# A gated projection and a recurrence on one core: the first block of x in three transfers, maxima summed later, the last step added in rows

## The chip, the cores and the metric

One NeuronCore of a Trainium2 chip runs the whole kernel. The metric is the device time of one execution in microseconds. Engines are named as in the profile: PE is TensorE, DVE is VectorE, ACT is ScalarE, POOL is GpSimd, SP is SyncE. SP and ACT also issue transfers, each on a queue of its own (q1 is SP's, q10 is ACT's). "f32" and "f16" are 4-byte and 2-byte floats.

## The reference

x has 32 sequences of 512 steps with 512 features. All arithmetic is f32.

```python
scale = 1 / sqrt(512);  ys = cond * scale
d   = rsqrt(einsum('bi,io->bo', ys*ys, W0*W0) + 1e-8)
y   = einsum('bsi,io->bso', x * ys[:, None, :], W0) * d[:, None, :]
x1  = x + y
xw  = einsum('ntd,dh->nth', x1, Wx) + b
h_t = tanh(xw_t + h_{t-1} @ Wh)          # 512 steps one after the other, h_0 = cond
out = x1 + h
```

## The kernel before

The 512 steps are cut into 32 blocks of 16 (`STEPS`), and a block is a window of the main loop. For 128 features at a time (`NC` = 4 groups) the 32 sequences and 16 steps of a block lie as 512 columns. Everything is ordered by semaphores that are written out by hand; each engine runs its own list in order, so a wait at the head of a list holds all that stands behind it.

**The main loop.** In window n, PE does one recurrent product per step (`chain`, L878: 32 passes of 128 columns) and fills the time in between with `PASSES` = 6 product tiles for the blocks ahead: y of block n+1 (three f16 products for one f32 product), xw of block n+1 and the first quarter of y of block n+2. ACT takes tanh in two halves (`h_done`), DVE turns each half of h (`h_turned`), PE goes on. DVE copies the next step's xw into the accumulator ahead of time (`seed`, L584).

**The start**, up to the first recurrent product, is a list of its own, and it is what the change touches.
- SP loads x of block 0 in two halves of 8 steps (`x_half`, L254 to L258, four transfers for each, one for each group of 32 partitions), then the bias, x of block 1 (L263), Wx (L266), Wh (L269) and x of blocks 2 and 3. ACT's queue loads cond and W0 (L293 to L295) beside it.
- PE first multiplies zeros (L949 to L951: 12 rounds of four 512-column products). It then waits for W0 and multiplies block 0's x directly in f32: `first_y(half, c, k)`, one tile of 256 columns for each of 4x4 (c, k), `dem_products` (the denominator d) behind the first four tiles, two small products that mark the accumulators z, `w_sum(0, 2)` (the sum of the maxima that give W0's power of two), the second half of `first_y`, `top_sum(1)` (the same for x of block 1), then xw of block 0 in f32 (`xw_chunks(0)`, 16 parts of 512 columns in the order of `XW_PARTS`, L842). Between part 12 and part 13 stands `w_sum(2, 3)` (L978), which needs the maxima of Wx. Last comes the first quarter of y of block 1 (`y_chunk(1, 0)`, 12 tiles in f16). Three banks take four quarters of xw: the fourth, parts 13 to 16, waits until ACT has emptied the first (`XW_FREE`, `xwb_done`).
- DVE (L729 to L798) turns x (`turn_x`), scales it (`scale_x0`), takes the maxima of W0 (`top_w0`), finishes d, scales y (`scale_y`), takes the maximum of x of block 1 (`max_block`, `top_fold`, `top_spread`, `top_done`), turns x of block 1, reads the summed maximum (`top_hold`, `top_power`, `x1_up_of`, `ys_scale`), makes the low halves of W0 (`low_w0`, L720), turns the bias (L782), takes the maxima of Wx (`top_wx`), turns xw (`turn_xwb`, L573) with the power of Wx in between (`w_held`, `w_power`, `w_up`), and seeds the first step.
- ACT waits for the turned bias (L367) and then makes the f16 halves of block 1 (`xs_high`) and adds the bias to xw (`add_bias`, L332). `add_bias(0, 2)` waits for `turn_xwb(0, 0)` and `add_bias(0, 3)` for `turn_xwb(0, 1)`, since there are two buffers.
- POOL adds x to y (`sum_x1`), then scales x of block 1 and takes its low halves.

**The end.** After the last tanh DVE turns both halves of h (L626), adds x1 to h in turned form (`sum_step` into `o_last`), turns the sum into rows (L803), and ACT issues the last store (L386). The other steps of the last quarter are stored by SP and ACT a little earlier (`turn_last`, L600; L284, L383).

Of the kernel before, what the change touches and what calls it, by code (L numbers as in the profile page):

```python
# [9 lines left out]
ALU = mybir.AluOpType  # L10
# [3 lines left out]
G = 32  # L14
NJ = 4
# [3 lines left out]
NQ = STEPS // QT  # L19
HALF = STEPS // 2  # L20
PARTS = 2
PC = NC // PARTS
# [21 lines left out]
def build(nc, x, cond, w0, wx, wh, bias, out):  # L44
# [13 lines left out]
    with ExitStack() as ctx:  # L58
        def sb(name, shape, dt=F32):
            return ctx.enter_context(nc.sbuf_tensor(name, shape, dt))  # L60
# [4 lines left out]
        def sem(name):  # L65
            return ctx.enter_context(nc.semaphore(name))
# [58 lines left out]
        o_t = sb("o_t", [128, 2, QT * 128])  # L125
        o_last = sb("o_last", [128, 128])
        o_r = sb("o_r", [128, NQ, QT, 128])
# [44 lines left out]
        xs0_done = sem("xs0_done")  # L172
        x_half = [sem(f"x_half{i}") for i in range(2)]
        xs_scaled = sem("xs_scaled")
# [49 lines left out]
        def _(sp):  # L224
# [28 lines left out]

            for half in range(2):  # L254
                at = HALF * half
                for j in range(NJ):
                    sp.dma_start(x_in[G * j:G * j + G, 0, at:at + HALF],
                                 x_rows[j][:, at:at + HALF, :]).then_inc(x_half[half], DMA)  # L258
            sp.wait_ge(bias_clear, 1)
            sp.dma_start(bias_r[0:128:G, :], bias.rearrange("(j c) -> j c", j=NJ)).then_inc(bias_in, DMA)  # L260

            sp.wait_ge(x_half[0], NJ * DMA)
            load(1)  # L263
            sp.wait_ge(x_half[1], NJ * DMA)
            for j in range(NJ):
# [206 lines left out]
        def _(dve):  # L472
            def turn_x(m, q):
                if m == 0:
                    if q % 2 == 0:
                        dve.wait_ge(x_half[q // 2], NJ * DMA)
                elif q == 0:
                    wait_loaded(dve, m)
                    after(dve, x1_done, NC * (m - 1))
                nc.vector.transpose(  # L480
                    x_t[:, m % 2, :, QT * q:QT * q + QT, :].rearrange("p c t b -> p t c b"),
                    x_in[:, m % NX, QT * q:QT * q + QT, :]).then_inc(x_turned, 1)
# [117 lines left out]
            def turn_last(m):  # L600
                dve.wait_ge(o_turned, NQ * m + 2)
                sum_step(m, STEPS - 2, o_t[:, 1, (QT - 2) * 128:(QT - 1) * 128])
                dve.wait_ge(o_summed, NQ * m + NQ)
                dve.wait_ge(o_last_step, 1)
                dve.wait_ge(o_stored[NQ - 1], NJ * DMA * m)
                nc.vector.transpose(o_r[:, NQ - 1, 0:QT - 1].rearrange("p t c -> p (t c)"),
                                    o_t[:, 1, 0:(QT - 1) * 128]).then_inc(o_turned, 1)

            def window(n):
                far, ahead, nxt = n + 3, n + 2, n + 1  # L610
                for t in range(STEPS):
# [10 lines left out]
                    if t % QT == 0:  # L622
                        after(dve, o_summed, NQ * n + t // QT + 1 - NQ)
                    for part in range(PARTS):
                        dve.wait_ge(h_done, PARTS * (STEPS * n + t) + part + 1)
                        nc.vector.transpose(h_t[:, t, PC * part:PC * part + PC].rearrange("p c b -> p (c b)"),  # L626
                                            h_r[:, t % 2, PW * part:PW * part + PW]).then_inc(h_turned, 1)
# [48 lines left out]

            def scale_x0(half, c):
                if c == 0:
                    dve.wait_ge(x_turned, 2 * half + 2)
                at = HALF * half  # L680
                nc.vector.tensor_tensor(xs0[:, c, at:at + HALF], x_t[:, 0, c, at:at + HALF],
                                        ys[:, c:c + 1, :].broadcast_to([128, HALF, B]),
                                        ALU.mult).then_inc(xs0_done, 1)
# [44 lines left out]

            turn_x(0, 0)  # L729
            turn_x(0, 1)  # L730
            for c in range(NC):
                scale_x0(0, c)
            for k in range(NC):
# [7 lines left out]
            for c in range(NC):  # L741
                scale_x0(1, c)
            dve.wait_ge(dem_root, 1)
# [16 lines left out]
            nc.vector.tensor_scalar(ys_n[:, :, :].rearrange("p c b -> p (c b)"), ys_flat, wup[:, 1:2],  # L760
                                    2.0 ** -(W_UP + 1), ALU.mult, ALU.mult).then_inc(ys_done, 1)
            max_block(1)
            scale_y(0, 0)
            top_fold(1)
            scale_y(0, 1)
            top_spread(1)
            scale_y(0, 2)
            top_done(1)
            scale_y(0, 3)
            turn_x(1, 0)  # L770
            top_hold(1)
            turn_x(1, 1)
            top_power(1)
            turn_x(1, 2)
            x1_up_of(1)
            turn_x(1, 3)
            dve.wait_ge(ys_done, 3)
# [21 lines left out]
            for n in range(NB):  # L799
                window(n)  # L800
            sum_step(NB - 1, STEPS - 1, o_last[:, :])
            dve.wait_ge(o_last_step, 2)
            nc.vector.transpose(o_r[:, NQ - 1, QT - 1], o_last[:, :]).then_inc(o_last_step, 1)  # L803

        @block.tensor
        def _(pe):
# [25 lines left out]

            def first_y(half, c, k):

                ps, at = xw_ps[c - 1] if c >= 2 else y_ps[c], HALF * half
                pe.wait_ge(xs0_done, NC * half + k + 1)
                mm = tile(ps[:, at * B:(at + HALF) * B], w0_sb, cols(xs0[:, k, at:at + HALF]), c, k,
                          k == 0, k == NC - 1)
                if half == 1 and k == NC - 1:
                    mm.then_inc(y_done, 1)  # L840
# [107 lines left out]
            pe.wait_ge(tops_clear, 3)  # L948
            for _ in range(12):  # L949
                for j in range(NJ):  # L950
                    nc.tensor.matmul(xw_ps[0][G * j:G * j + G, :], warm[:, 0:G], warm[:, :], start=True, stop=True)  # L951
            pe.wait_ge(ys_done, 2)
            for k in range(NC):
                if k == 0:
                    pe.wait_ge(w0_in, NJ * DMA)
                for c in range(NC):
                    first_y(0, c, k)
                if k == 0:
                    dem_products()

# [9 lines left out]
            for c in range(NC):  # L970
                for k in range(NC):
                    first_y(1, c, k)
            top_sum(1)
            first_xw = xw_chunks(0)
            for _ in range(12):
                next(first_xw)
            pe.wait_ge(xheld_done, 1)
            w_sum(2, 3, wxtop_step, 3)  # L978
            for _ in first_xw:
                pass  # L980
            for _ in y_chunk(1, 0):
# [28 lines left out]
```

## Time and profile before

| | us |
|---|---|
| median of 3 runs (1157.67 to 1158.16) | 1157.98 |
| the profiled execution, its own time | 1157.98 |
| its span, from first to last instruction | 1156.0 |
| PE busy | 1141.1 (99%) |
| POOL busy | 770.0 (67%) |
| DVE busy | 729.1 (63%) |
| ACT busy | 506.3 (44%) |

A span is divided into the start, up to the first recurrent product at 47.4 us, 32 windows, and an end of a few microseconds after the last tanh. A PE that is shown as busy need not be at its full clock, so the granted clock is read beside it. A row of a timeline gives start, duration, engine and line, operation, what is written and read, the shape and the count; in brackets how long the engine was idle before it and who ended that.

### The profile page before, as it was taken

How to read it: one execution, taken by the hardware profiler on the slowest of the kernel's cores; microseconds unless marked ns; L12 is line 12 of the kernel's file. 1: busy time of each engine (PE TensorE's matmuls, PEld its weight loads, DVE VectorE, ACT ScalarE, POOL GpSimd, SP SyncE). 2: the span in 40 equal slices, each digit the busy share in tenths (PEclk: the TensorE clock that was granted, in tenths of full speed). 3: DMA queues.
4: the chain of work that ended last, by engine and by line, in shares of the span. 5: the costliest groups of instructions: out<-in, count | busy, mean ns of one | idle time of the engine just before them, and what ended most of it. 6: DMA issues, size and time to landing. Idle time of an engine off the chain costs nothing. (4 is left out here: it accounts for less than half of the span.)

```text
span 1156.0 us, 65953 instructions
## 1 busy us (share of the span) xinstructions
PE 1141.1 (99%) x29092; PEld 907.9 (79%) x29092; DVE 729.1 (63%) x2834; ACT 506.3 (44%) x1545; POOL 770.0 (67%) x637
## 2 busy tenths in 40 slices
PE   7999999999999999999999999999999999999998
PEld 4578888888888888888888888888888888888875
DVE  6766666666666666666666666666666666665543
ACT  2444444445444445444445444445444445444431
POOL 1687666777666777667777667777667777667731
PEclk8999999999999999999999999999999999999999
DMA  9412222222222222222222222222222222211111
GB/s 202 77 49 68 60 60 71 69 61 65 63 56 72 69 55 71 61 58 72 70 58 67 63 54 73 68 57 72 60 56 73 70 59 68 60 29 40 40 40 48
DMA packets 148909, 74.60 MB, mean 65 GB/s; under 512 B 15884, under 2 KB 147088, under 8 KB 148624
## 3 DMA queue, kind: packets, MB, share of 16 engines
q1 hardware_dynamic: 147672, 69.16, 24.8%
q8 instruction: 229, 3.75, 1.4%
q10 hardware_dynamic: 952, 1.23, 0.4%
q14 instruction: 56, 0.46, 0.1%
HBM read 36.77 MB, written 33.55 MB: 61 GB/s over the span
## 5 line engine op out<-in xcount | busy, mean ns | idle before, releaser
L886 PE MATMUL z<-wh_sb,h_t 128*32 128x128 f32 x16384 | 555.0, 273 | 2.2 <-DVE h_t L626 1.0
L886 PEld LDWEIGHTS z<-wh_sb,h_t 128*32 128x32 f32 x16384 | 494.3, 110 | 74.5 <-issue 9.3
L626 DVE STREAM_TRANSPOSE h_t<-h_r 128x64 f32<-128x64 f32 x1024 | 190.3, 224 | 406.8 <-ACT h_r L313 406.7
L313 ACT ACTIVATE h_r<-z 128x64 f32<-128x64 f32 x1024 | 173.6, 221 | 581.0 <-PE z L886 577.7
L404 POOL TENSOR_TENSOR x_lo<-x_s,x_hi 128x512 f16<-128x512 f32 x124 | 144.4, 1165 | 179.4 <-ACT x_s L330 179.4
L400 POOL TENSOR_TENSOR x_t<-yd,x_t 128x512 f32<-128x512 f32 x128 | 163.7, 1279 | 111.5 <-DVE yd L570 111.4
L810 PE MATMUL y_ps<-xs_hi,w_hi 128*32 128x512 f16 x2176 | 225.1, 379 | 0.0
L421 POOL TENSOR_TENSOR o_t<-h_t,x_t 128x512 f32<-128x512 f32 x127 | 161.7, 1285 | 76.4 <-DVE h_t L626 67.9
L810 PE MATMUL xw_ps<-x_hi,wx_hi 128*32 128x512 f16 x1984 | 211.5, 379 | 0.0
L810 PE MATMUL xw_ps<-x_hi,wx_lo 128*32 128x512 f16 x1984 | 211.5, 379 | 0.0
L810 PE MATMUL xw_ps<-x_lo,wx_hi 128*32 128x512 f16 x1984 | 211.5, 379 | 0.0
L810 PE MATMUL y_ps<-xs_lo,w_hi 128*32 128x512 f16 x1984 | 211.4, 379 | 0.0
L810 PE MATMUL y_ps<-xs_hi,w_lo 128*32 128x512 f16 x1984 | 211.3, 379 | 0.0
L411 POOL TENSOR_TENSOR xs<-x_t,ys_s 128x512 f32<-128x512 f32 x124 | 158.9, 1294 | 6.4 <-DVE ys_s L552 1.5
L416 POOL TENSOR_TENSOR xs_lo<-xs,xs_hi 128x512 f16<-128x512 f32 x124 | 143.5, 1169 | 2.2 <-ACT xs_hi L319 2.2
L591 DVE COPY z<-xwb 128x128 f32<-128x128 f32 x512 | 141.7, 277 | 1.1
L488 DVE TENSOR_REDUCE xmax<-x_in 128x1 f32<-128x128 f32 x448 | 121.2, 271 | 0.0
L341 ACT ACTIVATE xwb_t<-xw_ps,bias_t,xw_down 128x512 f32<-128x512 f32 x124 | 96.3, 776 | 13.5 <-PE xw_ps L810 13.5
L810 PEld LDWEIGHTS xw_ps<-x_lo,wx_hi 128*32 128x32 f16 x1984 | 71.7, 97 | 35.4
L810 PEld LDWEIGHTS y_ps<-xs_lo,w_hi 128*32 128x32 f16 x1984 | 71.4, 97 | 35.6
L327 ACT ACTIVATE x_hi<-x_t,x_up 128x512 f16<-128x512 f32 x124 | 89.6, 722 | 16.7 <-POOL x_t L400 11.6
L810 PEld LDWEIGHTS y_ps<-xs_hi,w_hi 128*32 128x32 f16 x2176 | 77.8, 97 | 19.3 <-issue 0.3
(87 smaller groups left out, 889.9 us busy)
## 6 DMA issues: line engine op xcount, KB each, us to landing
out_dram<-o_r SPq DMA_DIRECT2D x508, 64.0 KB, 1.8
x_in<-in_x_dram SPq DMA_DIRECT2D x448, 64.0 KB, 2.3
x_in<-in_x_dram SPq DMA_DIRECT2D x12, 256.0 KB, 6.9
x_in<-in_x_dram SPq DMA_DIRECT2D x8, 128.0 KB, 6.7
w_sb<-in_L_cond_weight_dram ACTq DMA_DIRECT2D x4, 256.0 KB, 6.6
wx_sb<-in_L_cond_Wx_dram SPq DMA_DIRECT2D x4, 256.0 KB, 7.4
wh_sb<-in_L_cond_Wh_dram SPq DMA_DIRECT2D x4, 256.0 KB, 6.4
out_dram<-o_r SPq DMA_DIRECT2D x3, 48.0 KB
```

The lines of the kernel that those rows point to most:

```text
L313: nc.scalar.activation(h_r[:, t % 2, at:at + PW], z[t % 2][:, at:at + PW], ACT.Tanh).then_inc(h_done, 1)
L341: nc.scalar.activation(xwb_t[:, c % 2], xw_ps[c % 3][:, :], ACT.Identity, bias=bias_t[:, c, 0:1], scale=xw_down[:, m % 2:m % 2 + 1]).then_ ...
L400: nc.gpsimd.tensor_tensor(x1_t[:, m % 2, c], yd[:, c % 2], x_t[:, m % 2, c], ALU.add).then_inc(x1_done, 1)
L404: nc.gpsimd.tensor_tensor(x1_lo[:, c], x1_s[:, c % 2], x1_hi[:, c], ALU.subtract).then_inc(x1_lo_done, 1)
L411: nc.gpsimd.tensor_tensor(xs[:, c % 2], x_t[:, m % 2, c], ys_s[:, c:c + 1, :].broadcast_to([128, STEPS, B]), ALU.mult).then_inc(xs_scaled, 1)
L416: nc.gpsimd.tensor_tensor(xs_lo[:, c], cols(xs[:, c % 2]), xs_hi[:, c], ALU.subtract).then_inc(xs_lo_done, 1)
L421: nc.gpsimd.tensor_tensor(o_t[:, q % 2].rearrange("p (t c b) -> p c t b", t=QT, c=NC), h_t[:, QT * q:QT * q + QT].rearrange("p t c b -> p ...
L488: nc.vector.tensor_reduce(xmax[:, t:t + 1], x_in[:, m % NX, t, :], AXIS.X, ALU.max, apply_absolute_value=True).then_inc(x_maxed, 1)
L591: nc.vector.tensor_copy(z[t % 2][:, 0:128], xwb[:, n % 2, t]).then_inc(z_seeded, 1)
L626: nc.vector.transpose(h_t[:, t, PC * part:PC * part + PC].rearrange("p c b -> p (c b)"), h_r[:, t % 2, PW * part:PW * part + PW]).then_inc ...
L810: mm = nc.tensor.matmul(ps[G * j:G * j + G, :], w[:, k, at:at + G], a, start=first, stop=last)
L886: mm = nc.tensor.matmul(z[t % 2][G * j:G * j + G, 0:128], h_t[:, (t - 1) % STEPS, k], wh_sb[:, k, 128 * j:128 * j + 128], start=False, sto ...
```

## The change

x of block 0 comes in three pieces (steps 0 to 3, 4 to 7, 8 to 15). The second is issued when the first has landed, the third right behind the bias. `turn_x`, `scale_x0` and `first_y` work on these three pieces; `dem_products` goes behind all 16 tiles of the first. The rounds of zero products are 24, not 12. `scale_y(0, 0)` and `scale_y(0, 1)` go ahead of `max_block(1)`, and more of x of block 1 is turned ahead of `top_hold(1)`. On PE `top_sum(1)` moves behind the first six parts of xw, and `w_sum(2, 3)` behind all 16. At the end DVE no longer turns the last h: x1 of the last step is turned into rows in `turn_last`, and after the last tanh one addition writes the output rows.

```diff
+FIRST = [(0, QT), (QT, HALF), (HALF, STEPS)]
...
-            for half in range(2):
-                at = HALF * half
+            def load_first(i):
+                a, b = FIRST[i]
                 for j in range(NJ):
-                    sp.dma_start(x_in[G * j:G * j + G, 0, at:at + HALF],
-                                 x_rows[j][:, at:at + HALF, :]).then_inc(x_half[half], DMA)
+                    sp.dma_start(x_in[G * j:G * j + G, 0, a:b], x_rows[j][:, a:b, :]).then_inc(x_first[i], DMA)
+            load_first(0)
+            sp.wait_ge(x_first[0], NJ * DMA)
+            load_first(1)
             sp.wait_ge(bias_clear, 1)
             sp.dma_start(bias_r[0:128:G, :], bias.rearrange("(j c) -> j c", j=NJ)).then_inc(bias_in, DMA)
-            sp.wait_ge(x_half[0], NJ * DMA)
+            load_first(2)
+            sp.wait_ge(x_first[1], NJ * DMA)
             load(1)
-            sp.wait_ge(x_half[1], NJ * DMA)
+            sp.wait_ge(x_first[2], NJ * DMA)
...
             def turn_last(m):
                 dve.wait_ge(o_turned, NQ * m + 2)
                 sum_step(m, STEPS - 2, o_t[:, 1, (QT - 2) * 128:(QT - 1) * 128])
+                nc.vector.transpose(x1_last[:, :].rearrange("p (c b) -> p c b", c=NC),
+                                    x1_t[:, m % 2, :, STEPS - 1, :]).then_inc(o_last_step, 1)
...
+                    if n == NB - 1 and t == STEPS - 1:
+                        break
...
             turn_x(0, 0)
+            for c in range(NC):
+                scale_x0(0, c)
             turn_x(0, 1)
             for c in range(NC):
-                scale_x0(0, c)
+                scale_x0(1, c)
...
-                scale_x0(1, c)
+                scale_x0(2, c)
...
+            scale_y(0, 0)
+            scale_y(0, 1)
             max_block(1)
-            scale_y(0, 0)
+            scale_y(0, 2)
             top_fold(1)
-            scale_y(0, 1)
+            scale_y(0, 3)
             top_spread(1)
-            scale_y(0, 2)
+            turn_x(1, 0)
             top_done(1)
-            scale_y(0, 3)
-            turn_x(1, 0)
+            turn_x(1, 1)
+            turn_x(1, 2)
             top_hold(1)
-            turn_x(1, 1)
+            turn_x(1, 3)
             top_power(1)
-            turn_x(1, 2)
             x1_up_of(1)
-            turn_x(1, 3)
...
-            sum_step(NB - 1, STEPS - 1, o_last[:, :])
+            dve.wait_ge(h_done, PARTS * STEPS * NB)
             dve.wait_ge(o_last_step, 2)
-            nc.vector.transpose(o_r[:, NQ - 1, QT - 1], o_last[:, :]).then_inc(o_last_step, 1)
+            nc.vector.tensor_tensor(o_r[:, NQ - 1, QT - 1], h_r[:, (STEPS - 1) % 2], x1_last[:, :], ALU.add).then_inc(o_last_step, 1)
...
-            for _ in range(12):
+            for _ in range(24):
...
             for k in range(NC):
-                if k == 0:
-                    pe.wait_ge(w0_in, NJ * DMA)
                 for c in range(NC):
                     first_y(0, c, k)
-                if k == 0:
-                    dem_products()
+            dem_products()
+            for k in range(NC):
+                for c in range(NC):
+                    first_y(1, c, k)
...
-                    first_y(1, c, k)
+                    first_y(2, c, k)
+            first_xw = xw_chunks(0)
+            for _ in range(6):
+                next(first_xw)
             top_sum(1)
-            first_xw = xw_chunks(0)
-            for _ in range(12):
-                next(first_xw)
+            for _ in first_xw:
+                pass
             pe.wait_ge(xheld_done, 1)
             w_sum(2, 3, wxtop_step, 3)
-            for _ in first_xw:
-                pass
             for _ in y_chunk(1, 0):
                 pass
```

## Rows read from the trace of the kernel before

**Rows 1.** Stretches: length, busy PE, PEld, DVE, ACT, POOL, granted clock, DMA share, GB/s.
```profile
0.00:47.40 47.40, 39.02 (x540) 20.74 (x544) 32.42 (x74) 14.52 (x24) 16.56 (x18) 0.93 0.87 163
47.40:1120.00 1072.60, 1072.47 (x27796) 866.60 (x27792) 681.64 (x2699) 484.95 (x1485) 747.58 (x615) 1.00 0.24 61
```

**Rows 2.** Timeline of PE, the start.
```profile
1.34 4.81 PE L951 MATMUL xw_ps<-warm 128*32 128x512 f16 x48 [1.34 <-POOL warm L390]
11.94 1.93 PE L810 MATMUL y_ps<-xs,w_sb 128*32 128x256 f32 x16 [5.79 <-DMA w_sb<-in_L_cond_weight_dram]
...
15.32 1.27 PE L942 MATMUL sum_ps<-w_sq,ys 128*32 128x128 f32 x32
...
22.05 3.64 PE L810 MATMUL y_ps<-xs,w_sb 128*32 128x256 f32 x64
...
29.79 10.48 PE L810 MATMUL xw_ps<-x_t,wx_sb 128*32 128x512 f32 x95
41.34 0.19 PE L935 MATMUL sum_ps<-wtop,ones 128*32 128x1 bf16 x4 [1.07 <-DVE wtop L704]
```

**Rows 3.** Stretches of one microsecond, columns as in rows 1.
```profile
8.00:9.00 1.00, 0.00 (x0) 0.00 (x0) 0.03 (x1) 0.00 (x0) 0.00 (x0) 0.96 1.11 224
...
15.00:16.00 1.00, 1.00 (x28) 0.80 (x24) 0.00 (x0) 0.00 (x0) 0.00 (x0) 0.63 1.27 212
```

**Rows 4.** Timeline of DVE, the start.
```profile
8.97 1.30 DVE L480 STREAM_TRANSPOSE x_t<-x_in 128x512 f32<-128x512 f32 x2 [3.14 <-DMA x_in<-in_x_dram]
...
16.66 0.29 DVE L736 TENSOR_SCALAR dem_s<-sum_ps 128x128 f32<-128x128 f32 x1 [2.32 <-PE sum_ps L942]
...
23.27 2.28 DVE L501 TENSOR_REDUCE xmax<-x_in 128x16 f32<-128x2048 f32 x1
...
31.23 0.12 DVE L524 TENSOR_SCALAR xheld<-sum_ps 128x1 f32<-128x1 f32 x1
...
33.35 4.79 DVE L722 SCALAR_TENSOR_TENSOR w_lo<-w_sb,wup,w_hi 128x512 f16<-128x512 f32 x4
38.06 0.30 DVE L782 STREAM_TRANSPOSE bias_t<-bias_r 128x128 f32<-128x128 f32 x1
...
41.73 0.12 DVE L708 TENSOR_SCALAR wheld<-sum_ps 128x1 f32<-128x1 f32 x1
...
42.15 0.70 DVE L575 STREAM_TRANSPOSE xwb<-xwb_t 128x512 f32<-128x512 f32 x1
...
46.53 0.30 DVE L591 COPY z<-xwb 128x128 f32<-128x128 f32 x1
```

**Rows 5.** Timeline of ACT, the start.
```profile
39.45 1.25 ACT L336 ACTIVATE xwb_t<-xw_ps,bias_t 128x512 f32<-128x512 f32 x2
...
45.06 0.69 ACT L336 ACTIVATE xwb_t<-xw_ps,bias_t 128x512 f32<-128x512 f32 x1 [0.31 <-PE xw_ps L810]
```

**Rows 6.** Timeline of the whole core, the end.
```profile
1151.62 1.28 SPq L285 DMA_DIRECT2D out_dram<-o_r  x3
...
1151.82 0.22 ACT L313 ACTIVATE h_r<-z 128x64 f32<-128x64 f32 x1
...
1152.36 0.29 DVE L597 TENSOR_TENSOR o_last<-h_t,x_t 128x128 f32<-128x128 f32 x1
...
1153.03 0.61 ACTq L386 DMA_DIRECT2D out_dram<-o_r  x1
```

**Rows 7.** Timeline of SP's queue, the start.
```profile
0.74 4.36 SPq L257 DMA_DIRECT2D x_in<-in_x_dram  x8
```

**Rows 8.** Transfers of the page: issue, count, size, us to landing.
```profile
x_in<-in_x_dram SPq DMA_DIRECT2D x448, 64.0 KB, 2.3
```

**Rows 9.** Queues from 4 to 10 us: packets, MB, share of 16 engines.
```profile
q10 hardware_dynamic: 532, 0.98, 68.5%
q1 hardware_dynamic: 1004, 0.49, 40.1%
```

**Rows 10.** Queues from 19 to 24 us: weights alone, columns as in rows 9.
```profile
q1 hardware_dynamic: 620, 1.13, 107.6%
```

More of the change, by code:

```diff
@@ L125, in build @@
         o_t = sb("o_t", [128, 2, QT * 128])
-        o_last = sb("o_last", [128, 128])
+        x1_last = sb("x1_last", [128, 128])
         o_r = sb("o_r", [128, NQ, QT, 128])
@@ L172, in build @@
         xs0_done = sem("xs0_done")
-        x_half = [sem(f"x_half{i}") for i in range(2)]
+        x_first = [sem(f"x_first{i}") for i in range(len(FIRST))]
         xs_scaled = sem("xs_scaled")
@@ L474, in turn_x @@
                 if m == 0:
-                    if q % 2 == 0:
-                        dve.wait_ge(x_half[q // 2], NJ * DMA)
+                    if q < len(FIRST):
+                        dve.wait_ge(x_first[q], NJ * DMA)
                 elif q == 0:
@@ L675, in _, with scale_x0 @@
             nc.vector.tensor_reduce(wtop_c[:, 1, 0:1], ys_flat, AXIS.X, ALU.max, apply_absolute_value=True).then_inc(wtop_step, 1)
-            def scale_x0(half, c):
+            def scale_x0(i, c):
+                a, b = FIRST[i]
                 if c == 0:
[L679 to L682, printed above, removed]
+                    dve.wait_ge(x_turned, b // QT)
+                nc.vector.tensor_tensor(xs0[:, c, a:b], x_t[:, 0, c, a:b], ys[:, c:c + 1, :].broadcast_to([128, b - a, B]),
                                         ALU.mult).then_inc(xs0_done, 1)
@@ L831, in y_chunk, with first_y @@
                 yield
[L833 to L839, printed above, removed]
+            def first_y(i, c, k):
+                ps, (a, b) = xw_ps[c - 1] if c >= 2 else y_ps[c], FIRST[i]
+                pe.wait_ge(xs0_done, NC * i + k + 1)
+                mm = tile(ps[:, a * B:b * B], w0_sb, cols(xs0[:, k, a:b]), c, k, k == 0, k == NC - 1)
+                if i == len(FIRST) - 1 and k == NC - 1:
                     mm.then_inc(y_done, 1)
@@ L952, in _ @@
             pe.wait_ge(ys_done, 2)
+            pe.wait_ge(w0_in, NJ * DMA)
             for k in range(NC):
-                if k == 0:
-                    pe.wait_ge(w0_in, NJ * DMA)
                 for c in range(NC):
                     first_y(0, c, k)
-                if k == 0:
-                    dem_products()
+            dem_products()
+            for k in range(NC):
+                for c in range(NC):
+                    first_y(1, c, k)
             for i in range(2):
```

## Prediction, made before the change was run

> **What bounds the kernel now.** I first split the span into three stretches [rows 1]: in the 1072.6 us of the main loop PE is busy for 1072.47 at a granted clock of 1.00. The change touches no instruction of it, so I carry it over unchanged and look only at the start (47.40 us, PE busy 39.02, mean clock 0.93) and at the few microseconds of the end. The timeline of PE [rows 2] shows the start as one queue: zeros until 1.34 + 4.81 = 6.15, a wait of 5.79 us for W0 until 11.94, y and the denominator, from about 29.6 on twelve parts of xw (96 passes; the row that begins at 29.79 has 95 of them in 10.48 us, 0.87 for a part), a gap until `w_sum(2, 3)` at 41.34, four more parts. Two things there are not work. The clock fell at 8.96 (mean of that microsecond 0.96, afterwards 0.50, that is 1.2 in place of 2.4 GHz), 2.8 us after the last zero product, and rose again at about 15.7 (0.63) [rows 3]. And part 12 would be over at 29.6 + 12 x 0.87 = 40.0, so the gap ahead of `w_sum` is some 1.3 us. The timeline of DVE [rows 4] then tells which engine ends last: DVE reads the summed maximum at 31.23, begins `low_w0` at 33.35, turns the bias at 38.06 and reads the sum of Wx's maxima at 41.73; ACT's first `add_bias` waits for that [rows 5]. So behind 31.23 the start is a chain DVE, ACT, PE, DVE, and it ends in the seed at 46.53.
>
> **The end, part by part.** The last tanh half is over at 1151.82 + 0.22 = 1152.04, and the last store is issued at 1153.03 [rows 6]. Between them stood two turns, an addition and a turn. Now there is one addition of the same shape, 0.29, and some 0.07 for two hand-overs: 1152.40, 0.63 earlier. The added turn of x1 (128x128, about 0.3 like the addition) lies ahead of the last tanh, where DVE has nothing else; but it delays the other stores of that quarter by 0.3. SP issues three of them from 1151.62 in 1.28 us, now until 1153.2, while ACT's last issue would be over at 1153.0 and not at 1153.64. The gain is thus between 0.43, if SP's third store now lands last, and 0.63. I take **0.6**.
>
> **x in three transfers.** Eight issues took 4.36 us, 0.545 each [rows 7], and a 64 KB load lands 2.3 us after its issue in quiet stretches [rows 8]. SP now waits for the first piece, and everything of its queue is held by that: the other pieces, bias, x of block 1, Wx. Between the first piece's last bytes and the second's first bytes q1 is empty for about a landing and an issue, 2.3 + 0.55, beside W0 rather more: I take 3.2 us, between 2.3 and 4. In that time W0 has the engines alone. Beside x it got 0.98 MB in 6 us, 0.163 MB/us, and both queues together 1.47 in 6, 0.245 [rows 9]; weights alone move 1.13 in 5, 0.226 [rows 10]. The gap is worth 3.2 x (0.226 - 0.163) = 0.20 MB to W0, and that is 0.20 / 0.163 = 1.24 us. **PE starts y at 10.7, not 11.94.** Bounds: 11.94, if a queue alone is no faster than it was beside x; 9.9, by 4 us at 0.245.
> How two queues share is the weak spot here. The row shows W0 with 0.98 of 1.47 MB, two thirds, while both run. The Trainium skill ("DMA: Bandwidth & Descriptors", Queues, rings and completion order) says that each engine goes round the queues and takes a packet of some 9 to 17 descriptors from each; W0's runs are 2 KB and x's 512 B, so by that W0 should get four fifths, 0.20 MB/us beside x. Then what W0 still lacks when the second piece starts would be over about 0.45 us earlier than by the row, and the whole forecast would be 1156.6, not 1157.1. The row decides.
> Wx, last in q1, is wanted by PE at 26. q1 has 3.15 MB ahead of its end; less the first piece (0.26) and what the second gets beside W0 (0.17), 2.72 MB at 0.226 from 9.0 on end at 21.0, some 2 us more until landed: 23. It is hidden by 3 us, and each microsecond beyond that would be paid in full.
>
> **Twice the zeros.** Twelve rounds took 4.81 us, the first 4 us of it at 0.43 a round, half speed. Twelve more at half of that, 0.22, are 2.6 us: PE ends at about 8.7, ahead of W0 by every bound, so they cost nothing. PE then idles for 2.0 us, less than the 2.8 after which the clock fell. No row shows a pause of 2 us, so both cases are open; I take the one that the clock stays, as 2.0 is below what was seen. What is gained is read from the tiles at 0.50: four tiles from 11.94 to 15.32 are 0.845 each where 64 passes (eight tiles) at the full clock took 3.64, at most 0.455 and 0.43 without the run-out [rows 2]. That is 1.65, and 0.2 more in the denominator's products: 1.85.
>
> **y.** As many columns as before: 32 tiles' worth x 0.43, 0.9 for the denominator, 0.5 for the marks and `w_sum(0, 2)`: 15.2 at the full clock. The stretch took 17.65, less 1.85 it is 15.8, so 0.6 went in a gap that I can't name and that may come back; twice as many instructions for the first half of the columns rather speak for it. I take 15.5: y ends at **26.2**, 3.4 us earlier. DVE must deliver for that: after x's half landed at 8.96 [rows 4] it was done with two turns, four scalings and W0's maxima at 14.34 (16.66 less its wait of 2.32). One turn (1.30 / 2 = 0.65) and half the scaling (0.7) now lie ahead; the second piece lands at about 11, so DVE is through at 11 + 4.0 = 15.0, and PE delivers the denominator's sum at 10.7 + 4.5 = 15.2. No one waits. From there to the end of `ys_n` are 23.27 - 16.66 = 6.6 us, to 21.9, and the first quarter of y is ready at about 21.
>
> **Maxima summed later.** `top_sum(1)` stood right behind y; now six parts, 6 x 0.87 = 5.2, lie ahead of it: 31.4. `w_sum` at 41.34 was read at 41.73, so `top_hold` comes at **31.8, 0.6 later than the 31.23 of before**. This eats most of what y gained. But from 31.23 to 33.35 DVE also turned three steps of block 1; now two of these lie ahead of the hold, where DVE has time: two scalings of y, `max_block` (2.28) [rows 4] and the rest bring it from 21.9 to about 29.5. One turn (0.65) and three dependent small steps (0.5; three such took 41.73 to 42.15) remain: `low_w0` begins at 31.8 + 1.15 = **32.95, 0.4 earlier**. From there nothing changes in order: the turned bias 4.71 later, the first `add_bias` 1.39 behind it (39.05), 0.63 for one of the two in 1.25 us [rows 5]: 39.7.
>
> **The second sum behind all parts.** PE is through with part 12 at 26.2 + 10.5 + 0.2 = 36.9 and waits for ACT to empty the first bank until 39.7; four parts, 3.5, then `w_sum` at 43.2, before which nothing waits on Wx's maxima any more. But DVE's list still has the reading of that sum ahead of `turn_xwb(0, 1)`, and behind that wait stand three of the four turns; ACT's last `add_bias` waits for the second. From `w_sum` to that turn were 0.81 (41.34 to 42.15), the turn is 0.70, so the last `add_bias` starts at 44.75 against 45.06 [rows 5], and the seed comes 0.3 before 46.53. The gap is gone, and its gain goes into a new wait of about the same length. `y_chunk(1, 0)` (12 x 0.22 = 2.6 from 43.2) ends ahead of the seed's copy. The second step waits for `max_block(2)` behind the seed, which moves with it.
>
> **Sum.** The profiled execution took 1157.98, of which 1156.0 is its span, and is the median of the runs as well. 0.3 at the start and 0.6 at the end: 1157.98 - 0.9 = **1157.1**.
>
> **The rivals.**
> - W0 comes early, by a longer gap or by more than two thirds beside the second piece, and the 0.6 us gap in y does not come back: PE starts at 9.9 (0.8 earlier) and y takes 15.2 (0.3): 1156.0. For it speaks that every microsecond of W0 goes through the whole chain one to one; against it that W0 alone must then move as much as both queues together. 0.22. (The skill's sharing by packets, above, goes half of that way.)
> - DVE does not get two turns done ahead of the hold (its margin is 31.8 - 29.5 = 2.3 us, made of POOL's sums and PE's quarters): then `low_w0` starts 2.1 behind the hold, at 33.9: 0.95 later than forecast, 1158.0. 0.15.
> - On the other side: the clock falls. Beside x the transfer of W0 gains nothing from the gap and PE starts y later than 8.7 + 2.8 = 11.5; from that point y starts at half speed as before. The doubled zeros then do not do what they say. 11.5 is 0.8 later than forecast and the cold tiles cost 1.85: 1159.75. 0.10.
>
> **How the numbers follow.** Forecast 0.50, with its own range 1156.5 to 1157.7; the rivals 0.22, 0.15, 0.10; 0.03 for the unforeseen on either side. The range takes in the first two rivals and the bound of W0's landing: 1155.7 to 1158.5. Faster or slower by over 0.2% (2.3 us, about what a measurement of this kernel can tell from no change) means below 1155.7 or above 1160.3: 0.15, the far half of the first rival; 0.07, the last one with another loss; 0.78 between.
>
> **What would show it.** In the profile of the changed kernel: the first product of y at 10.7 with a granted clock of 1.00 from 8 to 16 us; first xw at 26.2; `top_hold` at 31.8; `low_w0` at 32.95; PE idle ahead of part 13; DVE idle ahead of reading the sum of Wx at about 43.5; the seed at 46.2; the last issue 0.36 behind the last tanh. The prediction is wrong if y starts cold, if Wx is waited for, or if the seed moves by over 2 us.

## The result: 0.44% slower, and all of it in the start

| | before | after |
|---|---|---|
| median, us | 1157.75 | 1163.2 |
| lowest to highest of 5 | 1157.1 to 1158.16 | 1160.05 to 1165.14 |
| the profiled execution | 1157.98 | 1160.05 |
| its span | 1156.0 | 1158.1 |
| the seed of the first step in it | 46.53 | 48.96 |
| span less seed | 1109.5 | 1109.1 |

The ratio is 1.0044 [1.0033, 1.0056], 5.45 us by the medians; 1157.1 was forecast, and the range ended at 1158.5. The last row of the table is the first finding: behind the seed the changed kernel is no slower (nor is it in the execution of `after_again` below, 1162.1 less 52.60), so the loss lies ahead of it. The profiled execution of after is the fastest of its five. It explains 2.1 us; the usual ones lose more, and one of them is shown below (`after_again`).

The stretches of after, columns as in [rows 1]:

```profile
0.00:47.40 47.40, 40.01 (x696) 21.69 (x700) 30.60 (x74) 12.18 (x20) 14.96 (x16) 1.00 0.83 164
47.40:1120.00 1072.60, 1071.60 (x27756) 864.94 (x27748) 681.96 (x2698) 486.80 (x1486) 749.25 (x617) 1.00 0.24 61
```

The mean clock of the start is now 1.00 in place of 0.93, and still the start is longer. PE ran 696 products in it and not 540: 48 more zeros, 128 more products of y, and fewer of what comes at its end.

The timeline of PE in after, beside [rows 2]:

```profile
1.34 8.13 PE L963 MATMUL xw_ps<-warm 128*32 128x512 f16 x96 [1.34 <-POOL warm L396]
9.89 0.64 PE L823 MATMUL y_ps<-xs,w_sb 128*32 128x128 f32 x16 [0.42 <-issue]
...
16.79 0.51 PE L823 MATMUL xw_ps<-xs,w_sb 128*32 128x128 f32 x11
18.42 0.27 PE L823 MATMUL xw_ps<-xs,w_sb 128*32 128x128 f32 x1 [1.12 <-issue]
...
20.39 3.66 PE L823 MATMUL y_ps<-xs,w_sb 128*32 128x256 f32 x64 [0.27 <-DVE xs L692]
23.86 3.85 PE L823 MATMUL xw_ps<-xs,w_sb 128*32 128x256 f32 x64
28.90 5.36 PE L823 MATMUL xw_ps<-x_t,wx_sb 128*32 128x512 f32 x48 [1.18 <-DMA wx_sb<-in_L_cond_Wx_dram]
34.05 0.17 PE L911 MATMUL sum_ps<-xtop,ones 128*32 128x1 bf16 x1
...
42.48 3.64 PE L823 MATMUL xw_ps<-x_t,wx_sb 128*32 128x512 f32 x32 [3.04 <-ACT xwb_t L342]
45.94 0.19 PE L947 MATMUL sum_ps<-wtop,ones 128*32 128x1 bf16 x4
```

PE begins y as soon as the zeros are over (9.47) and W0 is there (9.80): at 9.89, not 11.94. The lead of 2.0 us, and what the warm start saves on top of it, have shrunk to 0.7 by 28.90, when xw begins (29.6 before). Of that went 1.40 in a stop in the middle of a tile (17.02 to 18.42, "issue": nothing that the profile shows is waited for), 0.27 for the third piece of x, 1.18 for Wx. Then the moved sum comes 5.2 us behind the beginning of xw, and PE stands 3.04 us ahead of part 13 for its bank.

DVE in after, beside [rows 4]:

```profile
18.44 0.71 DVE L486 STREAM_TRANSPOSE x_t<-x_in 128x512 f32<-128x512 f32 x1 [2.56 <-DMA x_in<-in_x_dram]
...
34.34 0.16 DVE L530 TENSOR_SCALAR xheld<-sum_ps 128x1 f32<-128x1 f32 x1 [3.01 <-PE sum_ps L911]
...
35.66 4.79 DVE L732 SCALAR_TENSOR_TENSOR w_lo<-w_sb,wup,w_hi 128x512 f16<-128x512 f32 x4
...
46.25 0.16 DVE L718 TENSOR_SCALAR wheld<-sum_ps 128x1 f32<-128x1 f32 x1 [2.13 <-PE sum_ps L947]
...
48.96 0.29 DVE L597 COPY z<-xwb 128x128 f32<-128x128 f32 x1
```

Before, DVE read the sum at 31.23 with no wait in front; now it has nothing to do for 3.01 us and reads it at 34.34. From there the chain is as forecast: `low_w0` 1.32 later, and 13.30 from `low_w0` to the seed (13.25 forecast). ACT, beside [rows 5], has the first `add_bias` 6.1 behind `low_w0`, as before:

```profile
41.76 1.25 ACT L342 ACTIVATE xwb_t<-xw_ps,bias_t 128x512 f32<-128x512 f32 x2
...
47.49 0.69 ACT L342 ACTIVATE xwb_t<-xw_ps,bias_t 128x512 f32<-128x512 f32 x1 [0.43 <-DVE xwb L581]
```

SP's queue, beside [rows 7], and two stretches of one microsecond (columns as in [rows 1]):

```profile
0.74 8.96 SPq L259 DMA_DIRECT2D x_in<-in_x_dram  x8
...
10.44 3.17 SPq L259 DMA_DIRECT2D x_in<-in_x_dram  x4
13.66 3.72 SPq L232 DMA_DIRECT2D x_in<-in_x_dram  x4
18.43 1.74 SPq L272 DMA_DIRECT2D wx_sb<-in_L_cond_Wx_dram  x4
```

```profile
8.00:9.00 1.00, 1.00 (x24) 0.56 (x20) 0.96 (x4) 0.00 (x0) 0.00 (x0) 1.00 0.53 118
...
12.00:13.00 1.00, 1.00 (x48) 1.00 (x42) 0.96 (x5) 0.01 (x1) 0.00 (x0) 1.00 0.18 50
```

The third piece is issued from 10.44 and is complete at 18.4 (13.4 for the second half before); Wx is issued behind that. In between the transfers have little to do: 50 GB/s from 12 to 13, where 4 to 10 us moved 245 [rows 9].

The end of after, beside [rows 6]:

```profile
1154.15 0.22 ACT L319 ACTIVATE h_r<-z 128x64 f32<-128x64 f32 x1
1154.40 0.29 DVE L816 TENSOR_TENSOR o_r<-h_r,x_last 128x128 f32<-128x128 f32 x1 [0.47 <-ACT h_r L319]
1154.72 0.61 ACTq L392 DMA_DIRECT2D out_dram<-o_r  x1
```

The last issue stands 0.35 behind the end of the last tanh; it was 0.99.

### The profile page after: what moved, and what is told of

It reads as the page before. It is cut to its first block and busy times, and to the rows that moved or that the text cites. A ratio compares the mean times of both kernels' runs of the same rounds, so it can differ in the third digit from the quotient of the medians.

```text
span 1158.1 us, 66311 instructions
## 1 busy us (share of the span) xinstructions
PE 1143.7 (99%) x29268; PEld 909.1 (78%) x29268; DVE 728.5 (63%) x2836; ACT 506.2 (44%) x1545; POOL 770.1 (66%) x637
```

## Experiments

The questions after that: what is the stop marked "issue", why is the usual execution 3 us worse than the profiled one, and which part of the change causes the loss? The expectations name theories by letters. A: the waits of SP's queue bring the third piece and Wx late. B: the moved sums, with nothing left over from y to pay for them. C: the clock, lost in pauses, makes the difference. D: PE's instruction list itself arrives late; the first half of y now takes twice as many products for the same columns. Kernels whose name begins with p_ are the kernel before with one part, those with u_ the changed kernel with one part undone.

### The changed kernel once more (after_again)

> The changed kernel once more, for its spread. Its profiled execution took 1160.05 us at a granted clock of 1.00, its other four 1162.6 to 1165.1 at mean clocks of 0.996 to 0.998. If the clock makes that difference (theory C), an execution of 1162 us or more shows a stretch at 0.50 in its first 30 us, some 4 to 9 us long, and one near 1160 none. If the transfers make it (theory A), the third piece of x or Wx lands another 2 us or more later than 18.4 and 28.8 us in the slow one, at a clock of 1.00. In both the first product of y comes near 9.9.

1164.28 (1163.1 to 1167.61), ratio 1.0063 [1.0046, 1.008]. Its profiled execution took 1163.98, with the hold (`top_hold`, where DVE reads the summed maximum) at 37.98 and the seed at 52.60. PE, then two stretches:

```profile
19.04 0.27 PE L823 MATMUL xw_ps<-xs,w_sb 128*32 128x128 f32 x1 [1.67 <-issue]
...
27.96 4.55 PE L823 MATMUL xw_ps<-xs,w_sb 128*32 128x256 f32 x51 [3.07 <-issue]
```

```profile
27.00:28.00 1.00, 0.04 (x4) 0.04 (x6) 0.14 (x1) 0.00 (x0) 0.00 (x0) 0.87 1.04 240
28.00:29.00 1.00, 1.00 (x12) 0.54 (x16) 0.00 (x0) 0.00 (x0) 0.00 (x0) 0.50 0.96 186
```

This execution, close to the median, has two stops, the second of 3.4 us (24.52 to 27.96), and the clock falls at its end: 54 products of y take 4.5 us where they took 3.0. Transfers were no worse here (the third piece at 15.9, no wait for Wx), so A does not explain the spread. The hold is 3.64 later than in the execution above: 3.4 + 0.5 of stops and 1.5 of clock, less 1.2 and 0.6 of waits for Wx and x.

### The first wait of SP's queue taken out (u_nowait)

```diff
             load_first(0)
-            sp.wait_ge(x_first[0], NJ * DMA)
             load_first(1)
```

> The changed kernel, with SP issuing the second piece of x right behind the first. Theory A (SP's wait for the first piece leaves q1 empty, so the third piece, x of block 1 and Wx come late): the third piece lands near 14 to 15 us in place of 18.4, Wx by 25 in place of 28.8, no wait of PE for Wx, seed at 46 to 47 in place of 48.96, time 1157 to 1158; the price is W0, which lands 1 to 2 us later than 9.8. Theory B (the moved sums cost the time): the seed stays within 0.5 us of 48.96 and the time near 1160. Theory C (clock): if PE waits longer than 2.8 us for W0, y starts at half speed and the time is 1 to 2 us more than A says.

1167.54 (1166.94 to 1168.15), ratio 1.0085 [1.0068, 1.0101]: slower still. All x of block 0 was issued by 7.2, the third piece was in by 13.2, DVE turned it at 16.1 with no wait, and Wx was not waited for, as A wants it. But PE stood 4.1 us ahead of the same product, and 0.7 us behind that pause the clock fell:

```profile
22.00 0.27 PE L822 MATMUL xw_ps<-xs,w_sb 128*32 128x128 f32 x1 [3.87 <-issue]
...
30.93 3.01 PE L822 MATMUL xw_ps<-xs,w_sb 128*32 128x256 f32 x51 [1.41 <-issue]
```

```profile
21.00:22.00 1.00, 0.00 (x0) 0.00 (x0) 0.36 (x2) 0.00 (x0) 0.00 (x0) 1.00 1.09 225
22.00:23.00 1.00, 1.00 (x32) 1.00 (x35) 0.00 (x0) 0.00 (x0) 0.00 (x0) 0.83 1.06 231
```

A falls as the main cause. DVE had all four scalings of the second piece done by 12.7, long before 22.00, so PE did not wait for data; and the transfers were full (1.09). What it waited for the next run and the records of the transfers tell.

### More products for the same columns (p_split_pe)

The kernel before; x comes in two halves as ever, but PE multiplies the first half of y in two runs of 128 columns. 128 products and 128 weight loads more, the same columns. The denominator's products go behind all 16 tiles of the first run, as in the change.

```diff
+FIRST = [(0, QT), (QT, HALF), (HALF, STEPS)]
...
             for k in range(NC):
                 for c in range(NC):
                     first_y(0, c, k)
-                if k == 0:
-                    dem_products()
+            dem_products()
+            for k in range(NC):
+                for c in range(NC):
+                    first_y(1, c, k)
```

> The kernel before, with the first half of y as two runs of 128 columns, the same data and the same transfers: 256 more instructions on PE, no other change. Theory D (PE's program comes in 16 KB blocks through the same transfer engines, and PE stops at its products 350 and 478, counted from its first, when a block is late): product 350 now falls behind the second run; half as long a tile halves the time that a block lasts, so PE stops there for 1 to 4 us with its operands ready, and resumes 1.3 to 1.4 us behind a 16 KB row of queue q8. Time 1158.5 to 1161.5. Theories A (SP's wait), B (moved sums): no difference, 1157.6 within 0.5.

1164.49 (1162.94 to 1165.88), ratio 1.0059 [1.0044, 1.0074]. Not one transfer was changed, and the kernel lost 7 us. PE, a stretch and DVE:

```profile
19.82 0.27 PE L812 MATMUL y_ps<-xs,w_sb 128*32 128x128 f32 x1 [0.81 <-issue]
...
27.94 0.37 PE L966 MATMUL z<-w_sq,ys 128*32 128x128 f32 x1 [4.41 <-issue]
```

```profile
28.00:29.00 1.00, 1.00 (x17) 0.87 (x20) 0.33 (x2) 0.00 (x0) 0.00 (x0) 0.50 1.22 191
```

```profile
28.62 0.16 DVE L710 TENSOR_SCALAR wheld<-sum_ps 128x2 f32<-128x2 f32 x1 [4.31 <-PE sum_ps L936]
```

The two stops are 5.8 of the 8.1 us by which xw begins later (37.62, before 29.56). The rest is about what the clock cost, which fell in the second stop: the next 64 products of y took 6.0 in place of 3.5. 1161.5 at most had been expected, without that. The moved denominator is a rival that this trace settles: DVE read its sum 2.0 later (18.64, before 16.66), but then idled 4.31 for the sum that PE makes behind the second stop.

The traces have the cause among their transfers. Beside the queues of SP and ACT there is a queue q8 of kind "instruction", whose records are of 16 KB. Transfers of after from 15 to 17.1 us, then q8 in all of before, columns as in [rows 9]:

```profile
q1 hardware_dynamic: 793, 0.39, 89.4%
q8 instruction: 1, 0.02, 5.1%
```

```profile
q8 instruction: 229, 3.75, 1.4%
```

In the table PE's products are numbered from the first zero product on, and the stops stand beside the single records of q8 (us). A stop runs from the start of the last product ahead of it to the start of the next; the idle time of a timeline is some 0.3 to 0.4 shorter, since there the last product still runs on. The stop in before is this row, 0.56 behind the start of the product ahead:

```profile
29.31 0.42 PE L810 MATMUL xw_ps<-xs,w_sb 128*32 128x256 f32 x3 [0.18 <-issue]
```

| kernel | ahead of product | PE stands | 16 KB record | its end to the next product |
|---|---|---|---|---|
| before | 350 | 28.75 to 29.31 | 26.57 to 27.85 | 1.46 |
| after | 350 | 17.02 to 18.42 | 15.24 to 16.97 | 1.45 |
| after_again | 350 | 17.10 to 19.04 | 16.19 to 17.62 | 1.42 |
| after_again | 478 | 24.52 to 27.96 | 25.33 to 26.66 | 1.30 |
| u_nowait | 350 | 17.86 to 22.00 | 19.27 to 20.61 | 1.39 |
| u_nowait | 478 | 29.15 to 30.93 | 28.06 to 29.40 | 1.53 |
| p_split_pe | 222 | 18.74 to 19.82 | 17.00 to 18.42 | 1.40 |
| p_split_pe | 350 | 23.25 to 27.94 | 25.22 to 26.51 | 1.43 |

Behind the first product of y, every stop of over 0.5 us for which the profile shows no releaser stands ahead of one of the products 222, 350 and 478, 128 apart whatever these products are, and ends 1.30 to 1.53 behind the end of a record of q8; so do the five in u_order, p_pieces and u_one_zero, told of below (1.33 to 1.48). 128 products with their 128 weight loads are 256 instructions; the 29092 products of all of before with as many loads make 227 times that, and q8 has 229 records. The Trainium skill ("Runtime: NRT & Kernel Launch", Instruction fetch mechanics) says that an engine's program is streamed to it in blocks of 16 KiB, 256 instructions, and that crossing a block is mostly hidden. The first half agrees with the table and with that count. The second agrees from 60 us on, where no trace has such a stop; in the start it does not hold, where a block cost 0.6 to 4.7 us.

The arithmetic explains when it shows. The record for product 350 started 1.7 (after) to 5.4 us (p_split_pe) behind the beginning of the block ahead of it, at 222; with 1.3 for the record and 1.4 until the product runs, that is 4.4 to 8.1 us. The block from 222 on lasted 6.8 us in before (21.94 to 28.75, tiles of 256 columns) and 3.4 in after (13.59 to 17.02, tiles of 128). So the old y hid most of it: 0.56 in before, and no stop at 350 in the other five traces with its wide tiles. In all seven with the smaller ones PE stood there, 1.3 to 4.7. In the main loop of after a block lasts 4.9 (128 of 27756 products in 1071.6 us) and none stops PE; there the transfers are busy 0.24 of the time, in the start 0.83. So the late record goes with full transfers; that they are its cause is not shown.

### The sums moved, and nothing else (p_order)

The kernel before with the change's order of DVE from `scale_y(0, 0)` to `x1_up_of(1)` and, on PE:

```diff
-            top_sum(1)
             first_xw = xw_chunks(0)
-            for _ in range(12):
+            for _ in range(6):
                 next(first_xw)
-            pe.wait_ge(xheld_done, 1)
-            w_sum(2, 3, wxtop_step, 3)
+            top_sum(1)
             for _ in first_xw:
                 pass
+            pe.wait_ge(xheld_done, 1)
+            w_sum(2, 3, wxtop_step, 3)
```

> The kernel before, with only the moved sums: top_sum behind six parts of xw, w_sum(2, 3) behind all, DVE's order changed to match. Theory B by the steps of the prediction, for y that ends at 29.6 as before: the hold at 35.2 in place of 31.23, low_w0 at 36.3 in place of 33.35, the seed 2.9 later, 49.4; time 1160.5. If the moved sums cost nothing (A or D alone): seed within 0.5 of 46.5, time 1157.6.

1162.12 (1161.44 to 1163.23), ratio 1.0039 [1.0026, 1.0052]: 4.6 us by the medians (1160.5 had been expected), the larger part of the change's loss. Its DVE and PE:

```profile
35.45 0.16 DVE L524 TENSOR_SCALAR xheld<-sum_ps 128x1 f32<-128x1 f32 x1 [2.49 <-PE sum_ps L899]
```

```profile
43.56 3.64 PE L810 MATMUL xw_ps<-x_t,wx_sb 128*32 128x512 f32 x32 [3.03 <-ACT xwb_t L336]
```

y ended at 30.0, 0.4 later than before. The sum waits for six parts more, DVE idles 2.49 us for it, the hold is 4.2 later, the seed (50.05) 3.5. B is shown.

### The change with the sums at their old places (u_order)

The same edit backwards, in the changed kernel; here PE's part:

```diff
+            top_sum(1)
             first_xw = xw_chunks(0)
-            for _ in range(6):
+            for _ in range(12):
                 next(first_xw)
-            top_sum(1)
-            for _ in first_xw:
-                pass
             pe.wait_ge(xheld_done, 1)
             w_sum(2, 3, wxtop_step, 3)
+            for _ in first_xw:
+                pass
```

> The changed kernel with the sums where they were before (top_sum right behind y, w_sum(2, 3) behind part 12, DVE's order of before). Theory B: the hold comes about 3 to 5 us earlier for the same end of y, PE's wait of 3.0 us for the first bank goes and one of about 1 us for Wx's maxima comes back; the time falls by 2.5 to 4 us, from 1163 to 1159 to 1160.5. Theory D: the stops at products 350 and 478 stay, so the time stays above the kernel before, 1157.6. If D were all of it: no change, 1163.

1158.44 (1156.57 to 1160.06), ratio 1.0006 [0.9997, 1.0015]: 4.8 us less than the change's 1163.2, where 2.5 to 4 had been expected. PE and, below, DVE of its profiled execution (its fastest):

```profile
18.00 0.27 PE L823 MATMUL xw_ps<-xs,w_sb 128*32 128x128 f32 x1 [1.04 <-issue]
...
25.28 3.22 PE L823 MATMUL xw_ps<-xs,w_sb 128*32 128x256 f32 x54 [1.43 <-issue]
```

```profile
29.96 0.12 DVE L530 TENSOR_SCALAR xheld<-sum_ps 128x1 f32<-128x1 f32 x1
```

The stops at 350 and 478 are there as in the change (both again 1.45 behind a record's end), so y gains little (it ends at 28.5, before at 29.6), and without the moved sums the kernel is where it began.

### x and y in three pieces, and nothing else (p_pieces)

The kernel before with `load_first`, `FIRST`, the waits of SP, and the piecewise `turn_x`, `scale_x0` and `first_y` of the change; zeros, order of the sums and end as before (the denominator stands behind the first piece). The core of it:

```diff
+            load_first(0)
+            sp.wait_ge(x_first[0], NJ * DMA)
+            load_first(1)
...
-            sp.wait_ge(x_half[0], NJ * DMA)
+            load_first(2)
+            sp.wait_ge(x_first[1], NJ * DMA)
             load(1)
-            sp.wait_ge(x_half[1], NJ * DMA)
+            sp.wait_ge(x_first[2], NJ * DMA)
```

> The kernel before, with only x of block 0 in three transfers and y begun on four steps (12 rounds of zeros). Theory A: W0 near 9.8, third piece of x near 16 to 18.5, y's last part waits for it until 20, Wx after 27; top_sum follows y directly; time 1157 to 1159. Theory C: PE idles from 6.1 to 9.8, the clock falls near 9 and y's first part runs at half speed. Theory D: at half speed a block lasts twice as long, so the stop at product 350 is under 1 us, and one at 478 is 1 to 3 us; time 1158 to 1161.

1158.14 (1156.5 to 1161.49), ratio 1.0006 [0.9996, 1.0016]: no difference that can be told, but a spread of 5 us. The profile fell on the slowest: y begins at 10.20, at half clock (0.50 from 8 to 14 us, with the old twelve rounds of zeros), and PE stands from 20.45 to 24.58 ahead of product 350, 1.48 behind a record. Under 1 us had been expected there, as at half clock a block lasts longer; but the clock was back at 14.4. In this execution the program's block took more than the earlier W0 gave; that it is also what spreads the others is not shown.

### One zero product of full width in each round (u_one_zero)

The changed kernel; the zeros are 24 products of 128 rows in place of 96 of 32.

```diff
-                for j in range(NJ):
-                    nc.tensor.matmul(xw_ps[0][G * j:G * j + G, :], warm[:, 0:G], warm[:, :], start=True, stop=True)
+                nc.tensor.matmul(xw_ps[0][:, :], warm[:, 0:128], warm[:, :], start=True, stop=True)
```

> The changed kernel, with one zero product of 128 output rows in a round in place of four of 32: 144 instructions fewer on PE ahead of y, the same 512 columns a round. Theory D: the stops stay at products 350 and 478 counted from the first, which are now 72 products later in the work, inside the last part of y with its 256 columns; the stop at 350 falls into the wait for x's third piece, the one at 478 is under 1.5 us; the clock does not fall behind it; time 1158 to 1160.5 and its runs closer together than 1160 to 1167. Theories A and B: as the changed kernel, 1160 to 1165. Rival within: the single product does not lift the clock, and y's first part runs at half speed.

1162.13 (1160.11 to 1164.03), ratio 1.0039 [1.0024, 1.0054]. y began at 10.08 at the full clock, so the narrow products were not needed for that:

```profile
10.00:11.00 1.00, 0.92 (x36) 0.95 (x40) 0.19 (x1) 0.99 (x2) 0.00 (x0) 1.00 0.19 55
```

1158 to 1160.5 had been expected. The numbers of the blocks held: with 72 products fewer ahead of them the stops move in y, but still stand at products 222 (15.46 to 16.25) and 350 (20.23 to 21.62). Wx was not waited for and the hold came 1.2 sooner than in after, at 33.10, but now the clock fell, 0.7 us behind the wait for the bank (PE, then a stretch):

```profile
41.23 5.34 PE L823 MATMUL xw_ps<-x_t,wx_sb 128*32 128x512 f32 x32 [3.03 <-ACT xwb_t L342]
```

```profile
42.00:43.00 1.00, 1.00 (x8) 0.21 (x4) 0.83 (x3) 0.29 (x1) 1.00 (x2) 0.50 0.00 0
```

5.34 for what took 3.64: in this execution, and in that of u_nowait (6.52), the wait that the moved sum makes cost twice.

### The zeros doubled, and nothing else (p_zeros)

The kernel before with:

```diff
-            for _ in range(12):
+            for _ in range(24):
```

> The kernel before, with 24 rounds of zeros and nothing else. PE then idles from about 8.7 to 11.9 us, 3.2 us, where 2.8 us after the last product the clock fell before. If the clock falls again (theory C): y at half speed, time as before within 0.3 us, 1157.7. If it stays: y ends 1.9 us earlier, and as the sum of the maxima follows y directly, the seed comes 0.5 to 1.5 us earlier: 1156.3 to 1157.2.

1157.73 (1156.98 to 1158.96), ratio 1.0002 [0.9992, 1.0011]. The zeros ended at 8.7 and W0 came at 12.19, 3.5 us later, and the clock was at 0.66 in that microsecond and at 0.50 in the next: y ran cold as before. Doubled zeros alone bridge too little; in the change, where W0 comes at 9.8, 0.3 behind their end, the clock stayed.

### The end in rows, and nothing else (p_tail)

The kernel before with the change's edits of `turn_last`, of the last step's turns and of the last addition:

```diff
-            sum_step(NB - 1, STEPS - 1, o_last[:, :])
+            dve.wait_ge(h_done, PARTS * STEPS * NB)
             dve.wait_ge(o_last_step, 2)
-            nc.vector.transpose(o_r[:, NQ - 1, QT - 1], o_last[:, :]).then_inc(o_last_step, 1)
+            nc.vector.tensor_tensor(o_r[:, NQ - 1, QT - 1], h_r[:, (STEPS - 1) % 2], x1_last[:, :], ALU.add).then_inc(o_last_step, 1)
```

> The kernel before, with only the last step added in rows. As predicted: the last store is issued 0.37 us behind the last tanh's end in place of 0.99, the time is 0.4 to 0.6 us less, 1157.2. Rival: SP's third store ends last and the time is that of before within 0.2 us.

1157.36 (1155.31 to 1158.0), ratio 0.9998 [0.9989, 1.0008]: too small to tell by time. In the profile the last issue stands 0.36 behind the last tanh (1150.71 to 1151.07; 0.99 before), and span less seed is 1108.7 against 1109.5.

### Zeros until W0 lands (p_warm36)

The kernel before with one edit, 36 zero products of full width in place of 48 narrow ones:

```diff
-            for _ in range(12):
-                for j in range(NJ):
-                    nc.tensor.matmul(xw_ps[0][G * j:G * j + G, :], warm[:, 0:G], warm[:, :], start=True, stop=True)
+            for _ in range(36):
+                nc.tensor.matmul(xw_ps[0][:, :], warm[:, 0:128], warm[:, :], start=True, stop=True)
```

> The kernel before, with 36 rounds of one zero product of 128 rows in place of 12 rounds of four: 24 instructions fewer on PE, zeros until about 11.2, so the pause ahead of y is under 1 us. Theory C: the clock stays, y ends 1.9 us earlier, the sum of the maxima follows at once: seed 1 to 1.9 us earlier, 1155.7 to 1156.7. Theory D: at the full clock a block of 256 instructions lasts 6.9 us in y, about as long as a block takes to come, so a stop of up to 1 us at product 350 can take half of it back.

1155.6 (1155.09 to 1156.71), ratio 0.9984 [0.9975, 0.9993]. PE, a stretch and DVE:

```profile
1.34 10.81 PE L950 MATMUL xw_ps<-warm 128*128 128x512 f16 x36 [1.34 <-POOL warm L390]
12.09 1.07 PE L810 MATMUL y_ps<-xs,w_sb 128*32 128x256 f32 x16
```

```profile
12.00:13.00 1.00, 1.00 (x21) 0.57 (x24) 1.00 (x2) 1.00 (x3) 0.00 (x0) 1.00 1.20 205
```

```profile
30.87 4.80 DVE L722 SCALAR_TENSOR_TENSOR w_lo<-w_sb,wup,w_hi 128x512 f16<-128x512 f32 x4
```

y starts 0.15 later than in before, but warm, in wide tiles: `low_w0` is 2.5 earlier, and so is the seed (44.06); the cold tiles (1.85 by the prediction) and the stop (0.56) of before make 2.4 of that. The block for product 350 is in at 26.10 and the product runs at 27.55, just without a stop.

### That, the end in rows, and DVE's work moved (best)

p_warm36 with the end of the change, and with the turned bias and the maxima of Wx taken from behind `low_w0` to the place around `scale_y(0, 3)`:

```diff
             top_done(1)
+            dve.wait_ge(bias_in, DMA)
+            nc.vector.transpose(bias_t[:, :, :].rearrange("p c b -> p (c b)"), bias_r[:, :]).then_inc(bias_done, 1)
+            top_wx()
             scale_y(0, 3)
+            top_turn(2, 3, wxtop_step, 1)
+            top_groups(2, 3, wxtop_step, 2)
             turn_x(1, 0)
```

> p_warm36 with the last step added in rows, and on DVE the turned bias and the maxima of Wx ahead of scale_y(0, 3) in place of behind low_w0. Expected from the rows of the kernel before: 1.9 us for the clock, 1.5 for ACT no longer waiting for the bias and PE no longer for Wx's maxima, 0.6 at the end: 1153.7. Rivals: DVE's 2.6 us of work, now ahead of the hold, delay it by as much (2.6 less its idle 1.6) and only the end and the clock pay: 1155.5; or a stop at product 350: 0.5 to 1 us more on either.

1154.73 (1154.37 to 1156.1), ratio 0.9978 [0.9969, 0.9987], faster than both kernels; 1 us less was hoped for.

```profile
30.36 0.12 DVE L524 TENSOR_SCALAR xheld<-sum_ps 128x1 f32<-128x1 f32 x1
...
32.49 5.71 DVE L727 SCALAR_TENSOR_TENSOR w_lo<-w_sb,wup,w_hi 128x512 f16<-128x512 f32 x4
```

The maxima (2.24) now stand ahead of the hold, which is 1.6 later than in p_warm36 (28.75), and the four of `low_w0` take 5.71 in place of 4.80. So the seed, at 43.85, is only 0.2 earlier; what is left of the gain is that of the end.

## Why the prediction was wrong, step by step

- **PE starts y at 10.7, warm.** Right, and better than that: 9.89 (9.81 in after_again), with the clock at 1.00 to the end of y in after. Its mechanism held: from 4 to 8 us W0's queue moved 0.93 MB, 0.23 MB/us against the 0.226 taken for a queue alone (0.67 MB before). The zeros ended at 9.47, not 8.7, still ahead of W0. The first rival's condition on the start was met; its y of 15.2 was not.
- **y takes 15.5 at the full clock.** This is the step that failed. The prediction counted columns and called the doubled number of instructions a doubt worth some part of 0.6 us. From the first product of y to its end were 17.5 us in after and 22.7 in after_again. The "0.6 in a gap that I can't name" was the same block ahead of product 350, 0.56; it came back as 1.4 to 1.9, and a second one of 3.4 with it. p_split_pe shows that more products, with no transfer changed, are enough for that. No rival had it; the prediction had left 0.03 to the unforeseen on that side.
- **The third piece is not waited for, Wx hidden by 3 us.** This step failed too, in after: DVE idled 2.56 for the piece, which landed at 18.4, and PE 1.18 for Wx. I had let SP's queue be held by the first piece alone; Wx is issued behind the third one's landing, and the queue ran nearly empty in between. In after_again and u_order neither cost PE a wait of its own, so the size varies. In u_nowait, without the first wait of SP's queue, both were in time and the kernel was slower, by the stops.
- **The sum behind six parts: hold 0.6 later.** The mechanism was right, and the prediction said that it eats what y gains. The sum's place costs 5.2; 34.34 in place of 31.8 is 2.5 late, of which 2.1 come from y, 1.2 from Wx, less 0.8 by the early start. p_order (+4.6) and u_order (-4.8) show it to be the largest term of the loss. So it is not the step that failed, but it had been set against a gain that did not come.
- **The wait for the bank.** Right in kind and size (2.8 forecast, 3.04 measured), but taken as an exchange for the old gap of 1.3. In u_nowait the clock fell in it, in u_one_zero just behind it, and parts 13 to 16 took 6.52 and 5.34.
- **From the hold to the seed.** Right to 0.2. The rival that DVE is late for the hold did not happen: it idled 3.01 ahead of it.
- **The end: -0.6.** Right in place: 0.35 behind the tanh, against 0.36 forecast; the gain is 0.4 by span less seed here, 0.8 in p_tail. By time it can't be told apart.
- **The slow rival** (the clock falls because W0 is late) was not what happened. Its 2.8 us, from the one fall in before, is no fixed time either: in p_zeros the clock fell 3.6 us behind the zeros. The clock did fall, later, at stops that none of the cases had. In the one execution near the median that was traced, they and the clock make more than the 3.64 us; what spreads the others, up to 1167.61, is not shown.

Two of the three signs of being wrong that the prediction named came: Wx was waited for, and the seed moved by 2.43 us. By medians the change without the moved sums is 0.7 us slower than before (u_order, by its interval not to be told from none), where y 3.4 us earlier and 0.6 at the end had been forecast; the sums cost another 4.8.

Open is why a record of the program starts 1.7 us behind its block in one execution and 5.4 in another. With the queues filled early it was late (4.8 in u_nowait, 1.7 in after), but no run changed that alone.

## What to carry to other kernels

Count an engine's instructions, not its columns only: smaller tiles used up the program faster than it arrived while the transfers were full, and the trace shows it as an idle time with the releaser "issue" and a record of the instruction queue that ended just before. A reduction at the head of a long chain should not stand behind filler work on its engine, not even when an advance elsewhere seems to pay for it; price the two separately. Where an engine idles ahead of its first data, wide zero products up to the landing kept the clock and cost nothing that shows (p_warm36, 0.16% faster).

## What was not expected of the hardware

- PE's program comes in records of 16 KB beside the data, one for each 128 products with their weight loads; where PE stands for one, the next product runs 1.30 to 1.53 us behind the record's end.
- One zero product of 128 rows did for the clock what four of 32 rows had done: 24 of them in u_one_zero, with y at 1.00, and 36 in p_warm36, at 1.00 until y and through it.
- The clock fell to 0.50 in or behind some pauses of 3 us at the bank (u_nowait 3.05, u_one_zero 3.03) and stayed at 1.00 in others of the same length (after 3.04, p_order 3.03).
